# Holding back the loads behind the first chunk until two warm-up products are done

**Trace summary.** How to read it: one execution, slowest core, us unless ns; L and a number is a source line. 1 busy time by engine, 2 the same in 40 slices (tenths; PEclk the granted TensorE clock), 3 DMA queues, 4 the chain that set the end, 5 groups by cost and what they waited for, 6 DMA issues and landing times.

```text
span 67.6 us, 899 instructions
## 1 busy us (share of the span) xinstructions
PE 62.5 (92%) x308; PEld 50.4 (74%) x308; DVE 45.3 (67%) x101; ACT 27.7 (41%) x51; POOL 12.1 (18%) x27
## 2 busy tenths in 40 slices
PE   2985999999999999999999999999999999999940
PEld 1314868889999888888588878888888788888920
DVE  1009999995599699998599899999999640000000
ACT  5306677977944210000339808500003304954620
POOL 4000004797000294000005900500000000000000
DMA  0899999999999999999930000000000000495462
GB/s 0 177 364 352 397 402 410 439 432 422 431 427 431 412 427 436 407 441 412 446 136 5 0 0 10 0 0 0 0 0 0 0 0 0 185 383 207 155 233 78
DMA packets 3891, 15.30 MB, mean 226 GB/s; under 512 B 688, under 2 KB 944, under 8 KB 2736
## 3 DMA queue, kind: packets, MB, share of 16 engines
q1 hardware_dynamic: 3888, 15.26, 57.1%
HBM read 13.16 MB, written 2.10 MB: 226 GB/s over the span
## 4 chain that ended last, share of the span: by engine, by line
PE 83%; DMA 6%; DVE 4%; ACT 2%; issue 1%; DVEq 0%
PE bank L491 24%; PE bank L493 23%; PE bank L492 23%; PE bank L514 8%; DMA xw<-xw_t 6%; PE bank L516 3%; DVE w_lo L345 2%; PE bank L523 1%; ACT w_hi L291 1%; DVE act_lo L341 1%; ACT xw L326 1%; DVE xw L350 1%; DVE w_hi L438 1%; DVE w_hi L442 0%; DVEq L444 0%
## 5 line engine op out<-in xcount | busy, mean ns | idle before, releaser
L491 PE MATMUL bank<-act_hi,w_hi 128*128 128x512 f32 (+1 forms) x64 | 24.6, 384 | 0.1
L492 PE MATMUL bank<-act_lo,w_hi 128*128 128x512 f32 (+1 forms) x64 | 24.1, 377 | 0.0
L493 PE MATMUL bank<-act_hi,w_lo 128*128 128x512 f32 (+1 forms) x64 | 24.1, 376 | 0.0
L379 DVE SCALAR_TENSOR_TENSOR w<-wq,wcoef,w 128x512 f32<-128x512 int32 x32 | 21.8, 745 | 0.9 <-DMA wq<-wq_t 0.8
L491 PEld LDWEIGHTS bank<-act_hi,w_hi 128*128 128x128 f32 x64 | 12.0, 188 | 2.8 <-DVE w_lo L345 0.5
L493 PEld LDWEIGHTS bank<-act_hi,w_lo 128*128 128x128 f32 x64 | 12.0, 188 | 2.3
L492 PEld LDWEIGHTS bank<-act_lo,w_hi 128*128 128x128 f32 x64 | 12.1, 188 | 2.1
L326 ACT ACTIVATE xw<-bank,b 128x512 f32<-128x512 f32 (+1 forms) x9 | 5.7, 640 | 5.6 <-PE bank L493 5.5
L514 PE MATMUL bank<-ag_hl,act_hi 128*128 128x272 f32 x32 | 7.6, 334 | 0.0
L516 PE MATMUL bank<-ag_hl,act_lo 128*128 128x136 f32 x32 | 7.2, 226 | 0.0
L282 ACT CAST w_hi<-w 128x512 fp32r<-128x512 f32 x4 | 2.5, 622 | 9.9 <-DVE w L379 9.9
(11 more groups left out here) (63 smaller groups left out, 56.7 us busy)
## 6 DMA issues: line engine op xcount, KB each, us to landing
wq<-wq_t SPq DMA_DIRECT2D x8, 1024.0 KB, 15.4
xw<-xw_t SPq DMA_DIRECT2D x4, 512.0 KB, 5.6
out_t<-xw SPq DMA_DIRECT2D x7, 256.0 KB, 2.1
x<-x_t SPq DMA_DIRECT2D x2, 512.0 KB, 7.7
w<-w_t SPq DMA_DIRECT2D x1, 1024.0 KB, 10.0
agbe<-agbe_t SPq DMA_DIRECT2D x1, 528.0 KB, 7.9
out_t<-xw SPq DMA_DIRECT2D x2, 128.0 KB, 1.8
si<-small_i SPq DMA_DIRECT2D x1, 24.0 KB, 6.8
```

The lines of the kernel that those rows point to most:

```text
L379: nc.vector.scalar_tensor_tensor(w1[:, q, c], wq[:, j % WQ_SLOTS, i % 2, c], wcoef[:, i:i + 1], w1[:, q, c], ALU.mult, ALU.add).then_inc(d ...
L491: nc.tensor.matmul(dst, w_hi, a_hi, start=first, stop=False)
L492: nc.tensor.matmul(dst, w_hi, a_lo, start=False, stop=False)
L493: return nc.tensor.matmul(dst, w_lo, a_hi, start=False, stop=last)
```

**Timings so far.**

| what | before |
| --- | --- |
| time, median of 3 (lowest to highest) | 69.59 us (69.5 to 70.82) |
| the profiled execution's own time | 69.38 us |
| span in the profile | 67.6 us |
| TensorE busy, products | 62.5 us (92%) |
| VectorE busy | 45.3 us (67%) |
| ScalarE busy | 27.7 us (41%) |
| queue of loads and stores, share of 16 engines | 57.1% |
| chain that ended last: TensorE, DMA, VectorE | 83%, 6%, 4% |

**Computes.**

```python
# layer 0: a dense product plus a gated low-rank product (8 experts, rank 16, top 2)
base = einsum('btd,od->bto', x, W)
logits = einsum('btd,ed->bte', x, Wr) + 5.0 * one_hot(language_ids)
topw, topi = top_k(logits, 2)
gates = sum(one_hot(topi) * softmax(topw)[..., None], axis=-2)
h = einsum('btd,erd->bter', x, A)
x = x + base + 2.0 * einsum('bter,bte,eor->bto', h, gates, B)
# layer 1: the weight is corrected by 8 integer matrices
W1 = weight + einsum('i,ijk->jk', scale * wscale, wq) + dot(scale, wzp)
b1 = bias + einsum('i,ij->j', scale * bscale, bq) + dot(scale, bzp)
x = x + einsum('bsi,oi->bso', x, W1) + b1
```

**Modification.** The first chunk of xw is issued alone. SyncE then waits until two of TensorE's eight products of zeros have been counted on a new semaphore, and issues chunks 1 to 3 and everything behind them in the same order as before. Each product of zeros now adds one to that semaphore.

```diff
+HOLD = 2
...
+        warm_mm = sem("warm_mm")
...
-            for k in range(KC):
+            sp.dma_start(xw[:, 0, :, :], xw_t[:, 0, :, :]).then_inc(xw_in[0], 16)
+
+            sp.wait_ge(warm_mm, HOLD)
+            for k in range(1, KC):
                 sp.dma_start(xw[:, k, :, :], xw_t[:, k, :, :]).then_inc(xw_in[k], 16)
...
             for _ in range(WARM):
-                nc.tensor.matmul(bank[T_BANK][:, :], zeros[:, 0:P], zeros[:, :], start=True, stop=True)
+                nc.tensor.matmul(bank[T_BANK][:, :], zeros[:, 0:P], zeros[:, :], start=True, stop=True).then_inc(warm_mm, 1)
```

**Estimate beforehand.** TensorE, busy from 8.94 us, was taken as the bound: first chunk 0.7 to 1.0 us sooner, second 0.1 to 0.3 us later against 0.7 us slack, net gain about 0.5 us, so 69.1 us, range 68.5 to 69.8.

**Outcome.** The kernel now needs 2.6% more time.

The changed kernel took 71.44 us (median of 4, 71.30 to 71.56), the kernel before 69.64 us beside it: ratio 1.0265, 95% interval 1.0234 to 1.0297. A median here is of all executions; a ratio compares fast executions alone, those within 1.5% of the fastest of their kernel. The profiled execution of the changed kernel took 71.56 us, its span is 69.8 us against 67.6 us, so the trace has to account for 2.2 us.

What follows compares the result with a forecast made beforehand.

Steps and rivals of the forecast that it cites:

- The end is set by TensorE: Whole kernel: TensorE is busy from 8.94 us, so only moving that start counts; net gain about 0.5 us.
- Later stages should keep it: Transposed products: VectorE's 1.07 us idle before the first low part absorbs slightly later weight pieces, keeping the gain.
- could land roughly 0.7 to 1.0 us sooner: First chunk's load: without 390 kB of later chunks in the queue, it lands 0.7 to 1.0 us sooner.
- lands 0.1 to 0.3 us later: Second chunk's load: issued about 1 us later, mostly hidden in the queue, so landing 0.1 to 0.3 us later.
- The sum for its split: Second chunk's split: 0.62 + 0.62 + 0.69 us from 6.30 us ends at 8.23 us, 0.7 us slack before 8.94.
- The strongest way to the other side: Start: underfilled queue, second chunk over 1 us later, TensorE's start 0.5 us later, 70.1 us; no separate chance given.

Runs made afterwards that it cites:

- both edits: The changed kernel with the hold moved behind the second chunk and two evacuations ahead of the weight's shift: one execution 69.27 us, three 71.05 to 71.18 us.

**Why the prediction was wrong.**

The prediction was 69.1 us, a gain of about 0.5 us; the kernel took 71.44 us, 1.8 us more than before. The main cause: the hold makes layer 1's weight land at 17.80 us instead of 15.56 us. ScalarE works in order and shifts that weight ahead of the first evacuation of an expert tile, and TensorE's fifth expert tile needs that evacuation. The fifth tile starts at 20.43 us instead of 18.24 us, and the span is longer by the same 2.2 us. With no hold and only this weight moved to land 2.84 us late the span grew by 2.8 us (72.20 us, ratio 1.0347). With no hold and only the second chunk 1.87 us late, later than in the changed kernel, the ratio was no more than 1.0114. With the hold in place and two evacuations moved ahead of the shift, so that the fifth tile no longer waits for the weight, the time fell from 71.44 to 70.96 us.

- "The end is set by TensorE, busy from 8.94 us on with hardly a gap, so the change is worth what it moves the start of that stretch." This is the step that failed worst. An engine without gaps is not an engine without limits: ScalarE's shift already stood in wait for the weight before (idle 0.77 us, ended by that load), and the evacuation behind it came only some 0.05 us before TensorE would have had to wait. The prediction looked at VectorE's 1.07 us of slack and not at this 0.05 us.
- "Later stages should keep it", because 1.07 us of idle time of VectorE absorbs slightly later weight pieces. That idle time was still there (1.08 us): the pieces of the integer matrices were not the limit. The load that was the limit, layer 1's weight, was not in the sum.
- The first chunk "could land roughly 0.7 to 1.0 us sooner". It was 0.24 us (4.83 against 5.07 us). The fastest of the sixteen engines completed its share 0.71 us sooner (3.57 against 4.28 us), but the slowest, which counts, only 0.24 us. The queue moved fewer bytes in that time (166 GB/s against 180 GB/s up to 5.07 us): what the later chunks gave up, the first did not get in full.
- The second chunk "lands 0.1 to 0.3 us later", as most of the hold is hidden in the queue. It was 1.65 us (7.92 against 6.27 us). The hold was well sized: about 1 us was expected, and the second chunk was issued at 2.25 us, some 1.1 us later. Hidden it was not, and half as much again came on top. The sum for its split held: 1.93 us was expected, and it took from 7.95 to 9.89 us.
- The strongest way to the other side was that the second chunk "lands over 1 us later, and TensorE's start slips by 0.5 us, giving 70.1 us". The direction was right, but this limit is not what set the time. TensorE's second row started 1.55 us late (10.49 against 8.94 us) without a wait ahead of it, because its first row ran at half pace; the split of the late chunk was done 0.6 us before that, at 9.89 us. Where the late chunk is the limit shows with two evacuations moved ahead of the shift: the first row was at full pace there, TensorE waited 1.92 us for the second chunk's split, the second row started 1.67 us late, and the span was 1.6 us longer than in the kernel before.

The delays stand side by side, and the latest one counts. In the changed kernel's trace TensorE came to its first expert tile 1.42 us late (15.93 against 14.51 us); the late weight made that 2.19 us at the fifth. With no hold and only the weight late TensorE was behind as well (second row at 10.75 us, second chunk on time), and the end followed the weight. This would also explain why the changed kernel's four times are so close together (71.30 to 71.56 us) while those of the kernel before go from 69.40 to 71.16 us beside the experiments: what TensorE loses or wins in its first row vanishes in the wait for the weight. That last sentence is argued from the traces, not run by itself.

What made the weight's lateness twice the hold is narrowed down and not settled. The engines came apart behind the gap between the first and the second issue (second chunk 2.67 us from first to last, and 3.54 us in another kernel with that gap). Without that gap they stayed at 0.72 us with no hold, at 0.84 us with the hold one chunk later and at 0.79 us with the hold ahead of everything. On the weight the picture is less clear: its shares completed 0.95 us apart in the kernel before, 1.3 to 1.6 us apart in the kernels with other orders or holds but not that gap, and 1.71 and 2.04 us apart in the two with it. That the weight itself was issued 2.59 us later (8.18 against 5.59 us) does not account for it as far as the trace tells, as its fastest share completed only 1.14 us later. On the Trainium skill's page "DMA: Bandwidth & Descriptors", in the section "Why a DMA increments its semaphore by 16 and not by 1", a transfer "runs on up to 16 SDMA engines that finish independently, and the semaphore counts them". The trace agrees: sixteen completions for each load, and the wait ends with the last. Why an engine that falls behind stays behind, and why SyncE's small issues stretch to 1.73 us at that time, no run here tells.

**What to carry to other kernels.**

A busy engine at 92% still hides limits: for every load behind the point of change, look for who waits for it last, and how much earlier than needed the work behind that wait is done. Here 0.05 us at an in-order engine decided, not the 1.07 us of slack elsewhere. A pause in the issues can be paid by every load behind it: here the second chunk landed 1.65 us late and layer 1's weight, issued eight loads further on, 2.24 us late. A pause between the first two loads can also leave the sixteen engines out of step (2.67 us on the second chunk, 0.72 us before), so that the slowest share is later than the pause was long.

**What the runs showed of the hardware that was not expected.**

TensorE's pace in its first row of products differs from trace to trace, and not in a way that follows the edits: it was fast in two of the eight kernels' traces and slow in six. The clock column of these windows reads 1.00, so the level is read from the spacing of starts: 0.46 us a product in the changed kernel's first row (5.59 to 7.44 us for four), 0.25 us in the kernel before, 0.23 us on the rows after it. That is the lower of the two levels (1.2 GHz) against the higher (2.4 GHz). The warm-up products, busy from 1.19 to 4.78 us, were the same in every kernel, and so was a pause of 0.8 to 1.2 us behind them in all but one. Yet the changed kernel with two evacuations moved had the fast row:

```profile
5.68 1.16 PE L547 MATMUL bank<-act_hi,w_hi 128*128 128x512 f32 x4 [0.90 <-ACT act_hi L269]
6.68 1.11 PE L551 MATMUL bank<-act_hi,w_lo 128*128 128x512 f32 x4
```

and the kernel with only the second chunk late had 2.04 us for the same four products after a pause of 1.17 us. The Trainium skill's page "TensorE: Matmul & The Clock Gate", section "What's actually happening", says that the gate's view of the engine does not restart with the kernel, so that the point where the clock rises depends on when the first product falls. The traces agree in so far as the same warm-up was followed by either pace. Where nothing else holds TensorE up, the slow row costs over a microsecond of start: with both edits, and the second chunk on time, the second row's first recorded product starts at 10.79 us, against 8.94 us before.
